# A two-layer attention and expert kernel: plain scatter of the first experts' rows, and an opening of its own for each attention

### What is the reference?

```python
x = x + tanh(g_xattn[0]) * mha(layernorm(x), ctx, Wq, bq, Wk, bk, Wv, bv, Wo, bo)        # 16 heads of 16
x = x + tanh(g_ffn[0])   * top2_moe(layernorm(x), router_w, router_b, W1, b1, W2, b2)    # relu, 1024 hidden, 8 experts
x = x + tanh(g_xattn[1]) * masked_causal_attention(layernorm(x), ctx, mask, Wq, Wk, Wv)  # no output weight
x = x + tanh(g_ffn[1])   * top2_mixer(layernorm(x), router_w, w_gate, w_up, w_down)      # silu gate, 512 hidden, 8 experts
return x
```

### Which lines change?

1. The first experts' rows are scattered without addition to a buffer of two rows per token, without the gate. The gates stay on the chip (`GT`). The copy of x in DRAM is gone: x stays on the chip, and the second attention loads the two rows of each token and adds them, gate times row, on DVE. The second experts keep the adding scatter.
2. The first group of each attention is written out ahead of the loop (`pe_first`, `act_first`, `dve_first`, `sp_first`, and lines in `pool_attention`): keys and values first, then the turned rows and the queries, in banks of their own, with 12 more matmuls on zeroes at the very start. The loop handles the groups after it.
3. The loads at the start are issued in the order of their use and waited for one by one.
4. The second attention's weights and its first two contexts are loaded during the first experts (`sp_ahead`), and the weights split at their end. The second context's first low part is made by DVE instead of POOL.

The diff, cut to its core:

```diff
-FIRST, LAST = -21, 147
+FIRST, LAST = -8, 147
 def grp(s, k):
     g, m = divmod(s - k + 16, 16)
-    return g if m == 0 and 0 <= g < NG else None
+    return g if m == 0 and 0 < g < NG else None
...
-        sum_d = [nc.dram_tensor("x1_scr", (T, D), F32, kind="Internal").ap(), A["out"]...]
+        ys_d = [nc.dram_tensor("ys_scr", (2 * T, D), F32, kind="Internal").ap(), A["out"]...]
...
+            for n in range(2):
+                place[L, "k", 0, n] = place[L, "q", 0, n] = (BK, BO_)[n]
+                place[L, "v", 0, n] = SB_[n]
+                place[L, "xt", 0, n] = (SB_[2], PTB[0])[n]
...
+        def pe_first(e, w, L):
+            if L == 0:
+                w.wait_ge(*s_kz[0, 0])
+                for n in range(WARM):
+                    e.matmul(PTB[1][:, :], KXR[:, 0:128], KXR[:, 0:512], start=True, stop=True)
+            for m in range(2):
+                pe_key(e, w, L, 0, m)
+            for h in range(2):
+                pe_value(e, w, L, 0, h)
+            for t in range(2):
+                pe_turn(e, w, L, 0, t)
+            for m in range(2):
+                w.wait_ge(*v_k[L, 0, m])
+                pe_query(e, w, L, 0, m)
...
         def pe_attention(e, w, L):
-            if L == 1:
-                experts_out(w, 0)
+            pe_first(e, w, L)
...
+        def act_first(e, w, L):
+            if L == 0:
+                act_weight(e, w, 0, 1)
+                act_context(e, w, 0, 0)
+                act_weight(e, w, 0, 0)
+                act_weight(e, w, 0, 2)
+            else:
+                w.wait_ge(*m_dn[0, NT - 1, 1])
+                act_context(e, w, 1, 0)
+            for m in range(2):
+                act_key(e, w, L, 0, m)
+            for h in range(2):
+                act_value(e, w, L, 0, h)
+            for n in range(2):
+                act_turn(e, w, L, 0, n)
+            for m in range(2):
+                act_query(e, w, L, 0, m)
...
-        def act_y(e, w, L, i):
...
-                y = YB[a][:, 0:D] if L else yo[:, i % 2, a]
-                e.activation(yo[:, i % 2, a], y, ACT.Copy, scale=xg[:, i % 4, a:a + 1]).then_inc(*a_y(L, i, a))
...
-                    if L == 0 and q == 1 and i >= 2:
-                        act_y(e, w, 0, i - 2)
...
+        def dve_add_rows(e, w, b):
+            w.wait_ge(*d_yl[b % 3][b])
+            e.scalar_tensor_tensor(X[:, b], YL[:, b % 3, 0], GT[:, 0, b:b + 1], X[:, b], ALU.mult, ALU.add).then_inc(*v_c.up())
+            w.wait_ge(*v_c.now)
+            e.scalar_tensor_tensor(X[:, b], YL[:, b % 3, 1], GT[:, 1, b:b + 1], X[:, b], ALU.mult, ALU.add).then_inc(*v_yl(b))
...
+        def dve_first(e, w, L):
...
+            else:
+                w.wait_ge(*a_ct[1, 0])
+                e.tensor_tensor(CT[:, 1], CX[:, 0], CT[:, 0].bitcast(F32), ALU.subtract).then_inc(*v_ct(1, 0))
+                for m in range(2):
+                    dve_key(e, w, 1, 0, m)
+                dve_mask(e, w, 0)
+                for b in range(G):
+                    dve_add_rows(e, w, b)
+                    dve_stats(e, w, 1, b)
+                dve_rsqrt_start(e, w, 0, slice(0, G)).then_inc(*v_st1(1, 0))
+                w.wait_ge(*v_st1[1, 0])
+                rsqrt_steps(e, w, v_c, 0, slice(0, G), (0, 1, 2)).then_inc(*v_c.up())
+            for n in range(2):
+                dve_norm(e, w, L, 0, n)
...
         def dve_attention(e, w, L):
+            dve_first(e, w, L)
...
+                for j in range(G):
+                    if L == 1 and (g := grp(s, -3 + j)) is not None:
+                        dve_add_rows(e, w, g * G + j)
...
         def dve_experts(e, w, L):
...
+                for i in WORDER[1]:
+                    dve_weight(e, w, 1, i)
...
         def pool_attention(e, w, L):
             if L == 1:
-                experts_out(w, 0)
+                w.wait_ge(*m_dn[0, NT - 1, 1])
+                pool_mask(e, w, 0)
...
         def pool_y(e, w, L, i):
...
+                if L == 0:
+                    ins = e.indirect_dma_start(ys_d[0], at, yo[:, r, a, :], None, bounds_check=2 * T - 1, oob_is_err=False)
+                else:
+                    ins = e.indirect_dma_start(ys_d[1], at, yo[:, r, a, :], None, bounds_check=T - 1, oob_is_err=False, compute_op=ALU.add)
...
+        def sp_rows(e, w, b):
+            if b >= 3:
+                w.wait_ge(*v_yl[b - 3])
+            e.dma_start(YL[:, b % 3], ys_d[0].rearrange("(k b p) d -> p b k d", k=2, p=128)[:, b]).then_inc(*d_yl[b % 3](b))
...
+        def sp_first(e, w, L):
+            if L == 0:
+                e.dma_start(WS[:, 1], A["w_qkvo"][:, 1]).then_inc(*d_ws[1](0))
+                sp_context(e, w, 0, 0)
+                sp_load_x(e, 0)
+                e.dma_start(WS[:, 0], A["w_qkvo"][:, 0]).then_inc(*d_ws[0](0))
...
             else:
-                w.wait_ge(*v_y[0, NT - 1, 1])
-                for n, name in enumerate(("Wq", "Wk", "Wv")):
-                    e.dma_start(WS[:, n], ...).then_inc(*d_w2(n))
+                w.wait_ge(*v_h[0, NT - 1, 3])
+                sp_mask(e, w, 0)
                 experts_out(w, 0)
-                sp_load_x(e, 1, 0)
+                for b in range(3):
+                    sp_rows(e, w, b)
+                sp_keys(e, w, 1, 0)
+                sp_rows(e, w, 3)
+                sp_keys(e, w, 1, 1)
...
             for i in range(NT):
+                if L == 0 and i == 2:
+                    sp_ahead(e)
+                    for g in range(2):
+                        sp_context(e, w, 1, g)
```

More of the change, by code:

```diff
@@ L24 @@
 ROW = D + 2
+ROWS = (D + 1, D + 2)
 W0N = 2 * F0 + 8 * D + 8
@@ L32 @@
 NPB, NPT = 3, 3
+WARM = 12
 RV = 6
@@ L233, in program @@
         ident = cst[:, C_ID:C_ID + 128]
-        sview = [v.rearrange("(b p) d -> p b d", p=128) for v in sum_d]
+        oview = A["out"].rearrange("b s d -> s b d")
         xin = A["x"].rearrange("b s d -> s b d")
@@ L250, in program @@
         tile2 = [(L, i, a) for L in LL for i in range(NT) for a in range(2)]
-        d_w = mark("d_w", range(8), 16)
+        d_ws = [mark(f"d_ws{n}", [0], 16) for n in range(4)]
+        d_bq, d_cst, d_small = mark("d_bq", [0], 16), mark("d_cst", [0], 16), mark("d_small", range(5), 16)
         d_x = [mark(f"d_x{g}", [g], 16) for g in range(NG)]
@@ L256, in program @@
         d_k = [mark(f"d_k{r}", [(L, b, h) for L, b in bats if b % 2 == r for h in range(8)], 16) for r in range(2)]
-        d_xl = [mark(f"d_xl{g}", [g], 16) for g in range(NG)]
-        d_xs = mark("d_xs", grps, 16)
+        d_yl = [mark(f"d_yl{r}", [b for b in range(B) if b % 3 == r], 16) for r in range(3)]
+        d_out = mark("d_out", range(NG), 16)
         d_sc = [mark(f"d_sc{r}", [(L,) + p.key + (z, j) for L in LL for p in PARTS if p.g % 2 == r for z in range(2) for j in range(p.lo, p.hi)], 16) for r in range(2)]
@@ L270, in program @@
         s_wq = mark("s_wq", LL)
-        s_wh = mark("s_wh", [(L, i) for L in LL for i in range((4, 3)[L])])
-        s_wl = mark("s_wl", [(L, i) for L in LL for i in range((4, 3)[L])])
+        WORDER = ((1, 0, 2, 3), (1, 0, 2))
+        s_wh = mark("s_wh", [(L, i) for L in LL for i in WORDER[L]])
+        s_wl = mark("s_wl", [(L, i) for L in LL for i in WORDER[L]])
         s_bo, s_bomm, s_bov = (mark(n, [0]) for n in ("s_bo", "s_bomm", "s_bov"))
@@ L287, in program @@
         p_xb, a_ot, v_ot = (mark(n, range(B)) for n in ("p_xb", "a_ot", "v_ot"))
+        v_yl = mark("v_yl", range(B))
         v_rs2, a_xr, p_tok, v_lg, v_sel, v_ga1, a_gx, v_ga, v_rk, v_pi = (
@@ L296, in program @@
         m_dn, v_y = mark("m_dn", tile2), mark("v_y", [k for k in tile2 if k[0] == 0])
-        a_y = mark("a_y", tile2)
+        a_y = mark("a_y", [k for k in tile2 if k[0] == 1])
+        m_y = (v_y, a_y)
         a_w = [mark(f"a_w{n}", tiles) for n in range(4)]
@@ L380, in pe_proj, with pe_turn, pe_query, pe_key @@
             return ins
+        def pe_turn(e, w, L, g, t):
+            w.wait_ge(*v_ln1[L, g])
+            w.wait_ge(*d_cst[0])
+            bank = place[L, "xt", g, t]
+            for j in range(G):
+                ins = e.transpose(bank[:, j * 128:(j + 1) * 128], XN[:, j, t * 128:(t + 1) * 128], ident)
+            ins.then_inc(*m_xt(L, g, t))
+        def pe_query(e, w, L, g, m):
+            w.wait_ge(*s_wl[L, 0])
+            w.wait_ge(*v_xt[L, g, 1])
+            pe_proj(e, L, place[L, "q", g, m], 0, XT, m).then_inc(*m_q(L, g, m))
+        def pe_key(e, w, L, g, m):
+            w.wait_ge(*s_wl[L, 1])
+            w.wait_ge(*ct_low(L, g))
+            pe_proj(e, L, place[L, "k", g, m], 1, CT, m).then_inc(*m_k(L, g, m))
+        def pe_value(e, w, L, g, h):
+            w.wait_ge(*s_wl[L, 2])
+            for j in range(2):
+                bs = slice((2 * h + j) * 128, (2 * h + j + 1) * 128)
+                for t in range(2):
+                    ins = three(e, place[L, "v", g, h][:, j * 256:(j + 1) * 256], (CT[:, 0, t, bs], CT[:, 1, t, bs]),
+                                (WR[:, 2, 0, t], WR[:, 2, 1, t]), t == 0, t == 1)
```

(196 more changed lines are left out.)

239 lines of the change are left out of this document (110 added, 129 removed).

### Where does the old version spend its time?

How to read it: one execution, slowest core, us unless ns; L and a number is a source line. 1 busy time by engine, 2 the same in 40 slices (tenths; PEclk the granted TensorE clock), 3 DMA queues, 4 the chain that set the end, 5 groups by cost and what they waited for, 6 DMA issues and landing times.

```text
span 1845.8 us, 36500 instructions
## 1 busy us (share of the span) xinstructions
PE 1653.4 (90%) x12444; PEld 1559.8 (85%) x12444; DVE 1246.7 (68%) x2829; ACT 1235.0 (67%) x2873; POOL 876.2 (47%) x877
## 2 busy tenths in 40 slices
PE   3999989999499999999988599999999299999997
PEld 2898888888398988999988499989998299999997
DVE  2566656555578888898886456666666767676764
ACT  1666666656288877887876276666666177777775
POOL 2123332232456656676665311333332457777776
PEclk8999999999599999999999799999999599999999
DMA  2222221213567877888874322323322378888883
GB/s 94 47 58 75 66 67 47 75 53 92 147 185 211 220 204 204 219 223 211 213 201 129 91 53 63 85 83 87 87 58 81 117 205 232 232 232 230 228 232 108
DMA packets 215785, 255.90 MB, mean 139 GB/s; under 512 B 30768, under 2 KB 166192, under 8 KB 215472
## 3 DMA queue, kind: packets, MB, share of 16 engines
q1 hardware_dynamic: 185360, 218.26, 41.4%
q0 software_dynamic: 28608, 33.73, 9.3%
q10 hardware_dynamic: 1632, 1.59, 0.3%
HBM read 190.38 MB, written 49.97 MB: 130 GB/s over the span
## 4 chain that ended last, share of the span: by engine, by line
PE 62%; DVE 13%; ACT 7%; issue 6%; DMA 5%; POOL 2%; SPq 2%; another core or an unknown queue 2%; POOLq 0%; ACTq 0%; DVEq 0%
PE ps L372 13%; PE ps L374 13%; PE ps L373 13%; PE ps L490 11%; PE ps L392 5%; DVE KXR L1067 4%; DVE PTR L1096 3%; DMA U<-in_wpack 3%; DVE WR L1096 2%; ACT U L683 2%; PE ps L408 2%; PE ps L471 1%; ACT KXR L653 1%; POOL xs_scr L1175 1%
## 5 line engine op out<-in xcount | busy, mean ns | idle before, releaser
L1067 POOL TENSOR_TENSOR KXR<-U,KXR 128x1024 fp32r<-128x1024 f32 (+1 forms) x156 | 390.2, 2501 | 200.6 <-ACT KXR L653 200.6
L372 PE MATMUL ps<-QR,KXR 128*128 128x256 f32 x1248 | 363.4, 291 | 36.2 <-issue 23.2
L373 PE MATMUL ps<-QR,KXR 128*128 128x256 f32 x1248 | 356.1, 285 | 0.0
L374 PE MATMUL ps<-QR,KXR 128*128 128x256 f32 x1248 | 356.1, 285 | 0.0
L653 ACT ACTIVATE KXR<-U 128x1024 fp32r<-128x1024 f32 (+1 forms) x312 | 286.6, 945 | 78.3 <-DMA U<-in_wpack 55.7
L564 ACT ACTIVATE U<-ps,mx 128x128 f32<-128x128 f32 x1024 | 292.3, 381 | 13.0 <-DVE mx L927 7.5
L490 PE MATMUL ps<-VA,U 128*128 128x102 f32 x2048 | 271.1, 275 | 13.5 <-DVE U L937 9.5
L490 PEld LDWEIGHTS ps<-VA,U 128*128 128x128 f32 x2048 | 260.0, 194 | 25.3 <-DVE U L937 10.9
L372 PEld LDWEIGHTS ps<-QR,KXR 128*128 128x128 f32 x1248 | 240.0, 192 | 44.9 <-issue 29.3
L927 DVE TENSOR_REDUCE mx<-ps 128x4 f32<-128x512 f32 x256 | 175.4, 685 | 144.1 <-PE ps L408 62.0
L373 PEld LDWEIGHTS ps<-QR,KXR 128*128 128x128 f32 x1248 | 240.1, 192 | 0.0
(11 more groups left out here) (194 smaller groups left out, 4105.2 us busy)
## 6 DMA issues: line engine op xcount, KB each, us to landing
U<-in_wpack SPq DMA_DIRECT2D x234, 512.0 KB
U<-xs_scr SPq DMA_DIRECT2D x78, 258.0 KB
U<-in_wpack SPq DMA_DIRECT2D x78, 256.0 KB
KXR<-U SPq DMA_DIRECT2D x512, 32.0 KB
U<-in_ctx_t SPq DMA_DIRECT2D x16, 512.0 KB, 4.9
XR<-in_L_ffn_b SPq DMA_DIRECT2D x39, 128.0 KB
X<-in_x SPq DMA_DIRECT2D x8, 512.0 KB, 4.2
x_scr<-X SPq DMA_DIRECT2D x8, 512.0 KB
```

The lines of the kernel that those rows point to most:

```text
L372: e.matmul(o, wh, xh, start=first, stop=False)
L373: e.matmul(o, wh, xl, start=False, stop=False)
L374: return e.matmul(o, wl, xh, start=False, stop=done)
L1067: e.tensor_tensor(w_cols(L, WL, n), w_raw(L, n), hi, ALU.subtract).then_inc(*l_w[n](L, i))
```

### What were the times without the change?

| | |
|---|---|
| time, median of 3 (lowest to highest) | 1835.96 us (1834.67 to 1841.45) |
| the profiled execution: its time | 1848.75 us |
| its span in the trace | 1845.8 us |
| PE (matmul) busy | 1653.4 us, 90% |
| DVE busy | 1246.7 us, 68% |
| ACT busy | 1235.0 us, 67% |
| POOL busy | 876.2 us, 47% |
| bytes moved by DMA | 255.90 MB |

### Faster or slower?

The kernel now needs 2.6% less time.

| | median | range | ratio to before | 95% interval |
|---|---|---|---|---|
| before | 1836.45 us (4 runs) | 1834.67 to 1841.45 | | |
| after | 1788.91 us (4 runs) | 1786.14 to 1793.43 | 0.9739 | 0.9711 to 0.9767 |

The change made the kernel 47.5 us faster. The profiled execution of after took 1789.2 us, but that of before 1848.75, some 12 us above its median, so the two traces stand 58.4 us apart (spans 1845.8 and 1787.4).

What follows compares the result with a forecast made beforehand. The prediction placed the effect where PE idles, at the start and the seam, and inside two stages, first experts and second attention. It summed 1836 - 17 - 10 - 6 + 4 = 1807 us, range 1788 to 1826.

Steps and rivals of the forecast that it cites:

- the first experts: First experts' stage: ACT loses two scaling passes per tile, the scatter stops reading; PE's idle share is the ceiling; minus 6 us.
- The start: Kernel start to first row maximum: key weight and context loaded first, maximum near 31 us instead of 48.54; minus 17 us.
- The seam: Between first experts and second attention: keys and values fill PE's gap, first maximum near 1043 instead of 1052.83; minus 10 us.
- The second attention: Second attention: 64 row additions, 31 us, come to DVE, which has room; plus 4 us, by disturbance alone.
- The way to be slower: Second attention and seam: PE waits for most of 31 us of additions, seam's gain not won; about 1850 us; slower 0.05.

### Why was the prediction right in its direction and wrong in its sizes?

The prediction was 1807 us with a range of 1788 to 1826; 1788.91 us was measured. That it lies in the range, by 0.9 us, is luck: one of the four runs took 1786.14 us, and in the traces two terms missed by 39 and 7 us one way, and two by 5 us each the other. One of the four terms failed by a factor of seven.

**The failed step: the first experts, forecast at minus 6 us, gave minus 45 us in the traces.** The prediction named the two things that would be lighter, ACT's scaling passes and the scatter, but argued that PE was busy 224 of 240 us, that the gaps were the ceiling and that only a little of them would close. All of them closed: PE is busy 240 of 240 us, and a tile went from 12.89 to 11.89 us over 39 tiles. Even the ceiling was too low: a gap share of 15.81 in 240 us is 34 us of this stage. The main cause of the measured gain is that two things left that loop together, the addition in the scatter and ACT's scaling pass before it. With both put back into the changed kernel it took 1832.97 us, 0.9945 of before instead of 0.9739; that is 38 of the 48 us. With the addition alone put back it took 1806.25 us, with the pass alone 1803.53. In the stage itself, one trace each, they cost 17 and 16 us alone and 42 together. That is more than the sum by 9 us, where traces that should agree differ by up to 5.

What the rows show of the way between: both act on POOL, whose queue holds the scatters and the low parts of half the weights in one order. The adding scatter takes 1562 ns to issue per 128 rows, the plain one 1115; behind ACT's pass POOL stood idle 47.6 us in 300 before a scatter, and 11.9 us after. Behind each scatter stand low parts of weights, which then come late and side by side with DVE's. In the kernel before, PE's gaps came to 16.7 us in 300, and 12.5 us of them ended 0.10 us after POOL had made the low part of the next tile's first weights. With both put back it was 12.5 of 17.3 us, and after the change there was no gap. DVE's 128x512 subtraction of two operands in SBUF takes 0.68 us when POOL is not at one, and up to 4.08 us when it is; its mean went from 1744 to 1320 ns. Late low parts also free the raw weights late, so their next load comes late (ACT waited 34.4 us in 300 for it before, and such a wait is not listed after). But this wait was 48.4 us with the addition alone put back and 30.7 with both, so it does not measure the loss. That the two cost time is shown by the runs; this chain between is read from the traces, and no run took one link of it out. Nor was it tried how much of the addition's cost is its issue and how much the DMA engines' time or the wait for the landing of the scatter before.

The Trainium skill, page "SBUF — State Buffer", section "SBUF: two separate sides", says that the port pair which DVE and GpSimd share is an exclusive lock held for the whole instruction, and that a DVE operation with two inputs in SBUF wants it against a GpSimd one that reads SBUF. The trace agrees that the two contend: DVE's addition of 128x256 with one input from PSUM (`U<-ps,XR`) took 405 to 416 ns beside POOL's subtraction, 75 times in the windows before and after, and 413 at most otherwise, while the subtraction with both inputs in SBUF took 675 to 694 ns clear of POOL's before and up to 4077 beside it.

**The start, forecast at minus 17 us, gave minus 24, with its mechanism as forecast.** The low half of the context was expected at about 8 to 10.5 us; it ended at 10.5, where it had ended at 18.4. The first row maximum was expected at 31 us and came at 24.90. PE had 12 early matmuls on zeroes from 4.30 us, and the key projection then took 0.23 us a matmul where it had taken 0.43; no run took the 12 matmuls out. Nearly 6 us were lost at once, though at the last maximum of the first attention the gain was 21.6 us. The chain of waits after, from 24.98 us (the first number is the start, the second the duration):

```profile
24.98 0.59 SPq L1411
25.61 0.59 SPq L1385
26.24 4.89 DMA U<-in_ctx_t
31.16 1.06 ACT PTR L593
32.21 1.04 ACT U L665 x4
33.39 0.77 PE ps L389
```

The second group's context is loaded behind 16 issues of key loads, ACT waits for it ahead of its exponentials, and PE stands 5.17 us; after it matmuls take 0.43 us again, at a granted clock of 0.66 from 30 to 40 us. By the ninth maximum 17.8 us were left of 23.6.

**The seam, forecast at minus 10 us, gave minus 5.** From the last expert matmul to the first maximum it took 39.4 us before and 34.6 after. It was expected that keys and values would fill the gap, so that only the scatter, the loads of the rows and their work up to the queries would be serial. The chain after shows that POOL's clearing of the key tile is still on it, by way of the loads:

```profile
950.90 0.97 POOL ys_scr L1326
951.94 0.63 POOL U L1270
952.63 3.53 POOL KXR L1277
956.22 0.68 SPq L1411
...
961.42 2.79 DMA U<-ys_scr
964.24 0.50 DVE X L984
...
968.96 1.39 DVE U L1005 x4
...
981.97 0.70 DVE mx L1061
```

The fourth row load is issued behind the eight key loads of the first batch (0.59 to 0.68 us each), and these wait for the cleared tile. The clearing of the first half (3.53 us) stands on the chain where both halves stood (7.24 us). And with PE idle from 960 to 970 us the granted clock was 0.50 there and 0.52 in the next 10 us, so the query projections took 0.43 us a matmul, as they had before.

**The second attention, forecast at plus 4 us, gave plus 9.** It was argued that DVE had room and that only disturbance would cost. The room was there, but each group of 16 units went from 48.3 to 50.4 us. In each group one addition starts beside POOL's low part of the context and lasts 2.58 us instead of 0.48, on the chain of waits. Before, the DVE operations beside it had one input in SBUF and kept their lengths (0.42 us for the statistics). With additions of two of the 256 columns the meeting stayed (2.23 us), a group took 49.1 us and the stage gave 7 of its 9 us back; the kernel took 1783.49 us. What the last 0.8 us of a group are, the meeting or the loads of the rows, stays open.

**The way to be slower, 1850 us with additions in front of row maxima, did not come about**: the second attention grew by 9 us, against 31 us of additions.

### What carries over to other kernels?

When an engine's mean for one shape is well above its shortest, ask what it meets; here the means of DVE and POOL fell without any change to those instructions. A stage in which PE is busy 93% can hold most of a change's gain: look at every link that a removed pass or a shorter DMA issue had in front of work of the same queue, not at the removed busy time. And look for what ends each of PE's gaps: a view may name none, while another engine's work ends 0.10 us ahead of most of them. Put two removed links back one by one and together, in both kernels: either alone looked like a third of the gain from one side and like most of it from the other.

### What did the runs show of the hardware that was not expected?

- A DVE operation with both inputs in SBUF that waits for POOL's subtraction over SBUF ends a fixed time after it, by its own number of columns: 0.02 us for 2, 0.28 for 256, 0.56 for 512 and 1.08 for 1024. It then lasts 2.23 us for two columns (0.22 us otherwise), 2.58 us for 256 columns (0.48), up to 4.08 us for 512 columns (0.68). Its record begins before the wait, so waiting is booked as busy time of DVE.
- The one that starts first by the records does not always go first: from 600 to 900 us before, 22 of DVE's 128x512 subtractions began 0.17 to 0.54 us ahead of POOL's and ended 0.56 us after it. POOL waits too: its 128x1024 subtraction took 2.39 us at least, and up to 3.47 beside one of DVE's that went first.
- Issuing an adding scatter of 128 rows of 256 fp32 occupied POOL 1562 ns, and a plain one 1115 ns, in the same place of the loop. In the changed kernel the adding one took 1646 ns, and the plain one behind ACT's pass 1130 ns. In the kernel before, the plain one took 1120 ns.
